# A gated MLP with adapters on one core: the product's transpose moved from TensorE to VectorE and memory

## What was changed

The gated product is no longer transposed by TensorE. VectorE transposes its 32x32 squares (`turn`), SyncE stores the result to memory (`put`) and loads it back with the squares in their places in four transfers (`get`), and `act_t` splits from that buffer. Down batch 1 of tile i is done in the step of tile i+1, between its first two slices, and not at the end of its own step. The staging buffers of the weights become fewer (the new buffers take their place), `t_mask` and `td_mask` write their two copies with one instruction each, and the indices are laid out on two partitions.

```diff
-        act_sb = sb("act_sb", [P, F])
+        act_sb = sb("act_sb", [P, FC * P])
+        blocks = sb("blocks", [P, QUADS, BATCH, Q])
...
+            def put(tile, b):
+
+
+                n = len(batches[b])
+                sp.wait_ge(turned, tile.times(NS, b + 1))
+                s = (tile.parity * NS + b) % 2
+                sp.dma_start(turned_out[s, :, :, 0:n * Q], blocks[:, :, 0:n, :].rearrange("p k c j -> p k (c j)")
+                             ).then_inc(put_done, 16)
+
+            def get(tile, b):
+
+                s = (tile.parity * NS + b) % 2
+                n = len(batches[b])
+                sp.wait_ge(put_done, tile.times(16 * NS, 16 * (b + 1)))
+                for k in range(QUADS):
+                    sp.dma_start(at_raw[Q * k:Q * (k + 1), s, :, 0:n, :].rearrange("i q c j -> i q (c j)"),
+                                 turned_out[s, :, k, 0:n * Q].rearrange("(q i) m -> i q m", q=QUADS)
+                                 ).then_inc(moved, 16)
...
                 load_mix(i)
                 if more:
                     which = adapters(i + 2)
+                put(i, 0)
+                get(i, 0)
+                put(i, 1)
+                get(i, 1)
+                if more:
                     load_a(i + 2, which)
                 load_x(i, first=head)
+                put(i, 2)
+                get(i, 2)
                 if more:
                     load_b(i + 2, which)
                 store(i - 1)
@@ -436,21 +493,16 @@
                     act.wait_ge(w_done, ACT_PIECES)
...
             def act_t(tile, b, first=False):
                 s = (tile.parity * NS + b) % 2
-                act.wait_ge(at_mm, tile.times(NS, b + 1))
+                act.wait_ge(moved, tile.times(MOVED * NS, MOVED * (b + 1)))
                 if not (first and b < 2):
                     act.wait_ge(dn_mm, tile.times(NS, b - 1))
                 n = len(batches[b])
-                full = n if chunk_rows[batches[b][-1]] == P else n - 1
-                last = hi(at_hi[:, s, 0:full, :], tr_ps[:, 0:full * P].rearrange("p (c n) -> p c n", n=P))
-                if full < n:
-                    r = chunk_rows[-1]
-                    last = hi(at_hi[0:r, s, full, :], tr_ps[0:r, full * P:n * P])
-                last.then_inc(at_hi_done, 1)
+                hi(by_chunk(at_hi[:, s], n), raw_chunks(s, n)).then_inc(at_hi_done, 1)
...
+            def turn(tile, b, first=False):
+
+
+                dve.wait_ge(mul_done, tile.times(NS, b + 1))
+                if not (first and b == 0):
+                    dve.wait_ge(put_done, tile.times(16 * NS, 16 * b))
+                k0, n = batches[b][0], len(batches[b])
+                nc.vector.transpose(blocks[:, :, 0:n, :].rearrange("p k c j -> p c k j"),
+                                    act_sb[:, P * k0:P * (k0 + n)].rearrange("p (c k j) -> p c k j", k=QUADS, j=Q)
+                                    ).then_inc(turned, 1)
+
             def act_t(tile, b):
                 s = (tile.parity * NS + b) % 2
                 dve.wait_ge(at_hi_done, tile.times(NS, b + 1))
                 n = len(batches[b])
-                full = n if chunk_rows[batches[b][-1]] == P else n - 1
-                last = lo(at_lo[:, s, 0:full, :], tr_ps[:, 0:full * P].rearrange("p (c n) -> p c n", n=P),
-                          at_hi[:, s, 0:full, :])
-                if full < n:
-                    r = chunk_rows[-1]
-                    last = lo(at_lo[0:r, s, full, :], tr_ps[0:r, full * P:n * P], at_hi[0:r, s, full, :])
-                last.then_inc(at_done, 1)
+                lo(by_chunk(at_lo[:, s], n), raw_chunks(s, n), by_chunk(at_hi[:, s], n)).then_inc(at_done, 1)
 
...
                 td_mask(i - 1, first=second)
                 mul(i, 0)
+                turn(i, 0)
                 if nxt:
                     b_slice(i + 1, 0)
                 mul(i, 1)
+                turn(i, 1)
                 act_t(i, 0)
                 a_down(i)
                 if nxt:
@@ -705,13 +764,17 @@
                 td_t(i - 1)
                 h_sum(i - 1)
                 h_part(i - 1)
+                mul(i, 2)
+                turn(i, 2)
                 act_t(i, 1)
-                mul(i, 2)
                 if nxt:
                     b_slice(i + 1, 2)
                 b_down(i)
                 out_sum(i - 1)
 
+            if FC * P > F:
+                nc.vector.memset(act_sb[:, F:], 0.0).then_inc(pad_zero, 1)
+                dve.wait_ge(pad_zero, 1)
...
-            def act_transpose(tile, b, head=False):
-                pe.wait_ge(mul_done, tile.times(NS, b + 1))
-                if not (head and b == 0):
-                    pe.wait_ge(at_done, tile.times(NS, b))
-                for n, k in enumerate(batches[b]):
-                    r = chunk_rows[k]
-                    last = nc.tensor.transpose(tr_ps[0:r, P * n:P * (n + 1)], act_sb[:, P * k:P * k + r],
-                                               ident[:])
-                last.then_inc(at_mm, 1)
 
...
-            def step(i, prev=True, head=False, second=False, tail=False):
+            def step(i, prev=True, head=False, second=False):
                 dense(i, 0, 0, head=head)
                 dense(i, 0, 1, head=head)
                 if prev:
-                    act_transpose(i - 1, 2)
+                    down(i - 1, 1, head=second)
                 dense(i, 1, 0, head=head)
                 t_transpose(i, first=head)
                 if prev:
@@ -872,7 +925,6 @@
                 adapt(i, 1, 0)
                 dense(i, 1, 1, head=head)
                 adapt(i, 1, 1)
-                act_transpose(i, 0, head=head)
                 dense(i, 2, 0, head=head)
                 if prev:
                     td_transpose(i - 1)
@@ -881,19 +933,15 @@
                     adapt_down(i - 1)
                 adapt(i, 2, 0)
                 adapt(i, 2, 1)
-                act_transpose(i, 1, head=head)
                 down(i, 0, head=head)
                 if prev:
                     mix(i - 1, second=second)
-                if tail:
-                    act_transpose(i, 2)
-                down(i, 1, head=head)
...
-            step(last, tail=True)
+            step(last)
+            down(last, 1)
             down(last, 2, td_first=True)
...
```

More of the change, by code:

```diff
@@ L41 @@
 WARM_UP = 56
+Q = 32
+QUADS = P // Q
+BATCH = 4
 class Tile:
@@ L63, in of_parity, with build @@
         return self.pair * k + k * (self.offset // 2 + 1)
-def build(nc, x_rows, x_cols, w_gu, w_down, a_all, b_all, w_mix, indices, out):
+def build(nc, x_rows, x_cols, w_gu, w_down, a_all, b_all, w_mix, indices, turned_out, out):
     TILES, _, H = x_rows.shape
@@ L81, in build @@
     batches = [range(0, starts[1] // P), range(starts[1] // P, starts[2] // P), range(starts[2] // P, FC)]
-    BATCH = max(len(b) for b in batches)
+    assert BATCH == max(len(b) for b in batches)
+    MOVED = 16 * QUADS
     AGU = HC * 2 * RANK
@@ L133, in build @@
         ident = sb("ident", [P, P])
-        idx = sb("idx", [1, 2, indices.shape[2]], I32)
+        idx = sb("idx", [2, indices.shape[1]], I32)
         gu_ps = [bank(f"gu_ps{n}") for n in range(3)]
@@ L140, in build @@
         mix_ps = bank("mix_ps")[:, 0:H]
-        tr_ps = bank("tr_ps")
+        warm_ps = bank("warm_ps")
         t_bank = bank("t_bank")
@@ L146, in build @@
         idx_ld = sem("idx_ld")
-        w_ld = [sem(f"w_ld{n}") for n in range(10)]
+        w_ld = [sem(f"w_ld{n}") for n in range(8)]
         xt_ld = sem("xt_ld")
@@ L176, in build @@
         mul_done = sem("mul_done")
-        at_mm = sem("at_mm")
+        pad_zero = sem("pad_zero")
+        turned = sem("turned")
+        put_done = sem("put_done")
+        moved = sem("moved")
         at_hi_done = sem("at_hi_done")
@@ L207, in build @@
             pieces.append((wd_hi[0:n, k, 0:H], wd_lo[0:n, k, 0:H], w_down[k, 0:n, :]))
-        slots = [stage[:, n, :] for n in range(4)]
+        slots = [stage[:, n, :] for n in range(2)]
+        at_raw = stage[:, 2:4, :].rearrange("p s (q c j) -> p s q c j", q=QUADS, j=Q)
         slots += [xr[:, n, :] for n in range(2)]
@@ L214, in build @@
         slots += [buf[:, STAGE * n:STAGE * (n + 1)] for buf in (a_flat, act_sb) for n in range(2)]
-        slot_no = [*range(10), *range(8)]
-        A_PIECES, ACT_PIECES = 18, 10
-        slot_no += [n % 6 for n in range(len(pieces) - len(slot_no))]
+        slot_no = [*range(8), *range(6)]
+        A_PIECES, ACT_PIECES = 14, 8
+        slot_no += [n % 4 for n in range(len(pieces) - len(slot_no))]
         def slot(n):
@@ L232, in b_half, with by_chunk, raw_chunks, twice @@
             return (slice(0, SR), slice(SR, P)) if tile.parity == 0 else (slice(SR, P), slice(0, SR))
+        def by_chunk(ap, n):
+            return ap[:, 0:n, :].rearrange("p c (q j) -> p c q j", j=Q)
+        def raw_chunks(s, n):
+            return at_raw[:, s, :, 0:n, :].rearrange("p q c j -> p c q j")
+        def twice(ap):
+            return ap.unsqueeze(1).to_broadcast([P, 2, SR])
```

(42 more changed lines are left out.)

## The computation

```python
def lora_add(base, inp, A, B):
    t = jnp.einsum('bri,bni->bnr', A[0][idx], inp)
    return base + jnp.einsum('bor,bnr->bno', B[0][idx], t) * 0.5
gate = lora_add(x @ W_gate.T, x, A_gate, B_gate)
up = lora_add(x @ W_up.T, x, A_up, B_up)
act = jax.nn.silu(gate) * up
x = x + lora_add(act @ W_down.T, act, A_down, B_down)
x = x + jnp.einsum('bct,bcd->bdt', x, mix_weights[cond])
```

## Baseline

| | us |
|---|---|
| median of 3 runs | 983.32 |
| lowest to highest | 982.93 to 983.38 |
| span of the profiled execution | 980.3 |
| PE (TensorE matmul) busy | 961.5 (98%) |
| DVE (VectorE) busy | 461.9 (47%) |
| ACT (ScalarE) busy | 340.0 (35%) |
| DMA queue q1, share of 16 engines | 38.0% |
| share of PE in the chain that ended last | 94% |

### One profiled run, no edit

The page is one execution under the profiler, slowest core; times in us unless marked ns, Lnnn a source line. Parts: engine busy times, 40 slices in busy tenths (PEclk is TensorE's granted clock), DMA queues, the critical chain, the costliest instruction groups (busy, mean ns, idle before and its releaser), DMA issues.

```text
span 980.3 us, 16647 instructions
## 1 busy us (share of the span) xinstructions
PE 961.5 (98%) x5527; PEld 868.8 (89%) x5527; DVE 461.9 (47%) x870; ACT 340.0 (35%) x611; POOL 0.9 (0%) x7
## 2 busy tenths in 40 slices
PE   6989999999999999999999999999999999999998
PEld 5779999899899899899899899899898999998897
DVE  4854445344445344455344454344454444454433
ACT  4643334333334232334232334233334233343221
POOL 0000000000000000000000000000000000000000
PEclk9899999999999999999999999999999999999999
DMA  8854432334432434432434422434422334423300
GB/s 234 242 113 86 93 74 69 79 56 92 92 70 66 85 56 92 92 69 59 91 57 92 92 62 67 81 67 92 91 62 68 74 74 92 85 61 75 58 23 21
DMA packets 47521, 81.03 MB, mean 83 GB/s; under 512 B 12337, under 2 KB 31794, under 8 KB 45458
## 3 DMA queue, kind: packets, MB, share of 16 engines
q1 hardware_dynamic: 47506, 80.84, 38.0%
HBM read 72.42 MB, written 8.39 MB: 82 GB/s over the span
## 4 chain that ended last, share of the span: by engine, by line
PE 94%; DMA 2%; DVE 2%; SPq 1%; issue 0%; ACT 0%; ACTq 0%
PE d_banks L815 28%; PE gu_ps L767 17%; PE gu_ps L765 16%; PE gu_ps L764 16%; PE gu_ps L779 4%; PE gu_ps L781 4%; PE tr_ps L790 4%; DMA stage<-in_w_down 1%; DMA b_raw<-in_b_all 1%; PE d_banks L834 1%; PE d_banks L836 1%; PE t_bank L744 1%; PE mix_ps L847 1%; PE mix_ps L846 1%; PE mix_ps L848 1%; DVE b_gu L554 1%
## 5 line engine op out<-in xcount | busy, mean ns | idle before, releaser
L764 PE MATMUL gu_ps<-wgu_hi,xt_hi 128*128 128x480 f32 x768 | 300.1, 391 | 2.2 <-issue 1.3
L767 PE MATMUL gu_ps<-wgu_hi,xt_lo 128*128 128x480 f32 x768 | 293.2, 382 | 0.0
L765 PE MATMUL gu_ps<-wgu_lo,xt_hi 128*128 128x480 f32 x768 | 292.2, 381 | 0.0
L386 ACT ACTIVATE at_hi<-tr_ps 128x384 fp32r<-128x384 f32 (+2 forms) x128 | 55.3, 459 | 323.1 <-PE tr_ps L790 323.1
L764 PEld LDWEIGHTS gu_ps<-wgu_hi,xt_hi 128*128 128x128 f32 x768 | 145.1, 189 | 24.9 <-DVE wgu_lo L554 2.0
L554 DVE TENSOR_TENSOR at_lo<-tr_ps,at_hi 128x384 fp32r<-128x384 f32 (+2 forms) x128 | 63.8, 519 | 216.0 <-ACT at_hi L386 212.1
L767 PEld LDWEIGHTS gu_ps<-wgu_hi,xt_lo 128*128 128x128 f32 x768 | 144.6, 188 | 22.5
L765 PEld LDWEIGHTS gu_ps<-wgu_lo,xt_hi 128*128 128x128 f32 x768 | 145.0, 189 | 20.2
L815 PE MATMUL d_banks<-wd_hi,at_hi 128*128 128x256 f32 (+2 forms) x704 | 156.8, 303 | 0.6 <-DVE wd_lo L554 0.6
L815 PE MATMUL d_banks<-wd_lo,at_hi 128*128 128x256 f32 (+2 forms) x704 | 150.9, 295 | 0.0
L815 PE MATMUL d_banks<-wd_hi,at_lo 128*128 128x256 f32 (+2 forms) x704 | 150.8, 295 | 0.0
(11 more groups left out here) (61 smaller groups left out, 660.6 us busy)
## 6 DMA issues: line engine op xcount, KB each, us to landing
b_raw<-in_b_all SPq DMA_DIRECT2D x128, 204.0 KB, 5.8
a_raw<-in_a_all SPq DMA_DIRECT2D x128, 152.0 KB, 2.3
xt_raw<-in_x_cols SPq DMA_DIRECT2D x32, 256.0 KB, 6.6
xr<-in_x_rows SPq DMA_DIRECT2D x32, 256.0 KB, 2.9
out<-xr SPq DMA_DIRECT2D x32, 256.0 KB, 6.8
stage<-in_w_down SPq DMA_DIRECT2D x8, 256.0 KB, 4.4
mix_raw<-in_w_mix SPq DMA_DIRECT2D x128, 4.0 KB, 2.4
stage<-in_w_gu SPq DMA_DIRECT2D x8, 240.0 KB, 6.6
```

What stands on the lines that cost most here:

```text
L386: return nc.scalar.activation(dst, src, ACT.Copy)
L764: nc.tensor.matmul(ps, xt_hi[:, p, c, :], w_hi, start=(c == 0), stop=False)
L765: nc.tensor.matmul(ps, xt_hi[:, p, c, :], w_lo, start=False, stop=False)
L767: last = nc.tensor.matmul(ps, xt_lo[:, p, c, :], w_hi, start=False, stop=(j == 0 and c == HC - 1))
```

## Forecast, written ahead of the run

TensorE, 98% busy, was taken to bound the kernel. A wait of about 3.7 us per tile less 1.2 us of freed transposes loses 2.5 us, 77 us over 31 tiles: 1060 us, 1005 to 1105 in 8 cases of 10.

## Measured

The kernel now needs 8.4% more time.

| | before | after |
|---|---|---|
| median of 4 runs, us | 983.12 | 1066.65 |
| lowest to highest | 982.87 to 983.38 | 1060.99 to 1070.78 |
| span of the profiled execution | 980.3 | 1063.3 |
| first transpose of t in the third tile starts at | 90.91 | 110.33 |
| the same in the last tile | 948.54 | 1024.91 |

The changed kernel takes 1.0841 times as long (95% interval 1.0815 to 1.0868). The profiled execution took 1065.08 us by the runs' clock, with a span of 1063.3. The spans of before and after differ by 83.0 us, and the starts of each tile's transpose of t, read off the timeline, divide that in three: 19.4 us before the third tile, 57.0 us in the 29 tiles from there to the last, 6.6 us behind that. Seven of the 29 tiles take about 32.7 us (32.6 to 33.0); the others take 31.0 to 31.5, most often about 31.15.

The account below looks back on a forecast made before the run.

Parts of the forecast that it names:

- The mechanism: Each tile: adapt_down waits for td's split, which stands behind batch 0's split on ScalarE and VectorE; about 3.7 us.
- TensorE bounds the kernel: Whole kernel: TensorE is 98% busy and makes up 94% of the chain of waits.
- the transposes are worth 1.2 us per tile: TensorE, each tile: eleven transposes at 0.11 us each leave the chain, freeing 1.2 us, 39 us over 32 tiles.
- Batches 1 and 2 are hidden by other matmuls: Each tile: moving the second down batch gives batches 1 and 2 about 13 us of other matmuls, enough to hide in.
- The length of the wait: TensorE at adapt_down, each tile: a new path of 11.7 us against 8.0 us of room, a wait of about 3.7 us.
- the new path: Batch 0, each tile: VectorE transpose, store, four loads, then from the split's start to td's split's end; together 11.7 us.
- the room: From the product of slice 0 being done to adapt_down's start on TensorE, less three transposes: 8.0 us.
- the store: Part of batch 0's path to memory: at least 2.3 us, rather 3.5, because it has 512 short rows.
- Net loss per tile 2.5 us, 77 us in 31 tiles: Each tile: wait of about 3.7 us less 1.2 us of freed transposes; 2.5 us lost, 77 us over 31 tiles.
- Head and tail: First and last tiles: exposed last trip and weights sharing the queue, a few microseconds, for which nothing was put in.
- The other side: Store and loads overlap, some 3.5 us together; adapt_down never waits, 39 us come through, about 945 us; chance of faster 0.10.

## Review

### Why the prediction was right

The predicted time was 1060 us and the measured one 1066.65. The mechanism was the one that was named; that the sum came so close was luck, because its errors nearly cancelled.

**The main cause.** TensorE waits 66.8 us in all, once per tile, at `adapt_down` of the previous tile. It waits for td's split (td is the adapter's inner product of down), which stands on ScalarE and VectorE behind the split of batch 0, which waits for the trip through memory. With td's split moved ahead of the split of batch 0 the kernel took 1016.2 us; with h moved ahead of one more operation of VectorE too (h is x plus the down projection of the previous tile, summed on VectorE) it took 982.68, the time of the kernel before. Same trip, same transfers, same matmuls: the order of two engines was worth 84 us. That kernel still has the trip and every other part of the change; what they cost, in head and tail above all, is about what the freed transposes gave back.

**TensorE bounds the kernel, and the transposes are worth 1.2 us per tile: right, but not all of it came through.** With both reorderings a tile takes 28.84 us instead of 29.57. The rest, 0.48 us, is mostly a short gap and the slower start of the first down batch, 0.38 us together: `adapt_down` now comes closely ahead of it, with h in between. That it is h was read from the order and not tried.

**Batches 1 and 2 are hidden by other matmuls: right.** In the tiles in between TensorE never waits for their splits; it does once, 3.2 us, in the last tile, where nothing is left to hide the last trip. The kernel before with down batch 1 moved to the next step alone took 983.23 us, as without that.

**The length of the wait: right in its terms, too long in one.** The prediction compared the new path, from the product of slice 0 to the end of td's split, with the room, the time until TensorE comes to `adapt_down`. The room was put at 8.0 us and was 8.1 (493.45 to 501.56, where the wait begins). The path is 10.1 us (493.45 to 503.57), where 11.7 was forecast. VectorE's transpose took 0.59 us (0.6 forecast), the loads with their issue 3.2 (3.7), split to split 3.75 (3.85). The term that was mis-sized most is the store: 2.39 us, not 3.5. The reason given, 512 short rows, did not hold; the bound from the nearest load, 2.3 us, would have been better. The Trainium skill, in "DMA: Bandwidth & Descriptors", section "Anatomy of one DMA — SWDGE (gpsimd) path", gives for a transfer on GpSimd's path about 2.0 us of fixed cost, most of it the receipt of the last write, and a part that grows with the bytes. By that, as an estimate, store and last load (192 and 48 KB) are 4.0 us without the part for the bytes and 4.6 with it; here, on SyncE's queue, they took 2.39 and 1.89, 4.28 together.

**Net loss per tile 2.5 us, 77 us in 31 tiles: too much, and not of the parts that were summed.** The wait is 2.1 us, not 3.7; less the transposes it makes some 26 us in the 29 tiles in between (61.0 less 29 times 1.21), not 72. These tiles lose 57.0 us all the same; the rest is what the prediction had no term for. The first matmul of `adapt_down` behind the wait takes 0.38 instead of 0.12 us. The first down batch starts 0.38 us later and slower, which the kernel with both reorderings shows too and which is thus no cost of the wait. Together that is some 19 us. And in seven tiles the granted clock falls to its lower level behind the wait, 1.5 us each time, some 11 us. Most tiles lose 1.58 us.

**Head and tail: the step that failed.** They were named and left at nothing; they hold 26 us of the 83. Before the third tile TensorE is idle 29.4 us instead of 14.0; the largest of the new waits are 6.8 us at the first tile's down, for the weights of down, and 4.3 us at `adapt_down` in the second tile's step. In the first two tiles SyncE waits six times, 14.0 us in all, for a store before it issues the loads back, and in the first the weights of down come behind that; there are also fewer staging buffers, and in the tail the last trip is in the open (3.2 us). The kernel before with fewer buffers alone took 987.43 us, so some 4 of the 19 us in the head come from there, if the parts add. With td's split ahead and more weight loads issued before SyncE waits for the first tile's stores the kernel took 1014.24 us, against 1016.2 without that, which is within the scatter. How the larger part of the head's loss divides was argued from the trace and not shown.

**Why the sum came out.** With the store at 2.3 us, about what it took, the prediction's own sum gave 1023 us. The store put too long made up for head and tail, the matmuls behind the wait and the clock.

**The other side, about 945 us if the trip were short: its condition did not come about, and 945 stays unsupported.** It had `adapt_down` never waiting with store and loads at 3.5 us together; they took 5.6 (494.18 to 499.80). No run shortened the trip. What the runs show is that a kernel without the recurring waits, with both reorderings, took 982.68 us: 0.73 us per tile came through instead of 1.21, and head and tail took back the 21 us that this gave. With the wait at `adapt_down` removed by moving td's split alone, TensorE waited 37.0 us one step further, for h, which then stood behind the same split, at 29.9 us per tile.

### What to carry to other kernels

When an operand gets a longer way, its own reader may have time enough, and still the engines that handle it on the way may not: list everything that stands behind it in the order of every engine that waits for it, and who needs that, to the end of the list. The first such thing hides the next, so a reordering that removes a wait of 2.1 us may gain less than that until the second is moved too: here 1.2 us of wait for h came in its place. And a forecast that comes out is no proof of its terms: each has to be held against the trace. Head and tail want a term of their own as soon as a change puts waits into a queue that also loads the weights: with the best order tried, 28.84 us per tile against 29.57, they used up the 21 us that the 29 tiles between had gained.

### What the runs showed of the hardware

- A store of 192 or 256 KB in 512 rows of 384 or 512 bytes landed in 2.4 and 2.0 us, and each of the four loads of it in 1.9 and 2.0, while a load of 152 KB in 128 rows took 2.4 on the same page (medians). Packets under 512 bytes went from 12,337 to 52,786, and the queue's share only from 38.0% to 49.7%. These transfers in short rows took no longer than that load in long ones.
- VectorE transposed the squares of 128x384 fp32 in 0.58 us and of 128x512 in 0.71, about as long as a subtraction of the same size (0.56 and 0.67).
- A wait of about 2 us in every tile (1.9 to 2.75) let TensorE's granted clock fall to half in only seven of 29 tiles, at a loss of 1.5 us each; the seven waits ahead of that (1.97 to 2.75 us) and the others overlap in length. With waits of about 1.2 us in every tile (34.9 us in 29, the longest 1.8) the granted clock stayed at 1.00 between the third tile and the last.
